# Attention and routed experts on one core: chunk order of a head's sixth step, register reads, two waits and two moved normalisings

**Profile.** The page is one execution under the profiler, slowest core; times in us unless marked ns, Lnnn a source line. Parts: engine busy times, 40 slices in busy tenths (PEclk is TensorE's granted clock), DMA queues, the critical chain, the costliest instruction groups (busy, mean ns, idle before and its releaser), DMA issues. The chain is left out here.

```text
span 2123.6 us, 63298 instructions
## 1 busy us (share of the span) xinstructions
PE 1986.5 (94%) x25468; PEld 1361.5 (64%) x25468; DVE 1552.3 (73%) x2972; ACT 1515.9 (71%) x1981; POOL 1442.5 (68%) x818
## 2 busy tenths in 40 slices
PE   4999999999999999999999999999999998589997
PEld 1566666667666666676666666766666666466765
DVE  8777777776788887777788877777888874645554
ACT  3688878875887777758877777677777776155664
POOL 3588887883888878838878888567888886023332
PEclk8999999999999999999999999999999999799999
DMA  5222222222322222222222222222222221271110
GB/s 187 49 57 62 55 54 61 63 49 65 82 54 55 54 55 54 54 68 74 62 57 55 55 54 55 58 66 63 59 55 54 55 54 34 94 303 36 45 45 24
DMA packets 129586, 140.03 MB, mean 66 GB/s; under 512 B 45570, under 2 KB 94390, under 8 KB 128150
## 3 DMA queue, kind: packets, MB, share of 16 engines
q1 hardware_dynamic: 125557, 126.58, 23.2%
q0 software_dynamic: 3744, 9.39, 1.5%
HBM read 55.15 MB, written 26.15 MB: 38 GB/s over the span
## 5 line engine op out<-in xcount | busy, mean ns | idle before, releaser
L777 POOL TENSOR_TENSOR probs_split<-probs,probs_split 128x1024 f16<-128x1024 f32 x576 | 1223.2, 2136 | 281.1 <-ACT probs_split L882 272.9
L875 ACT ACTIVATE probs<-score 128x1024 f32<-128x1024 f32 (+1 forms) x640 | 655.9, 1025 | 346.4 <-PE score L1216 338.2
L1056 DVE TENSOR_REDUCE max_parts<-aux 128x1 f32<-128x512 f32 x1024 | 685.0, 689 | 92.6 <-PE aux L1216 84.3
L882 ACT ACTIVATE probs_split<-score 128x1024 f16<-128x1024 f32 (+1 forms) x640 | 653.6, 1021 | 0.0
L1326 PE MATMUL acc<-values,probs_split 128*128 128x65 f16 x5120 | 554.4, 193 | 7.6 <-POOL probs_split L777 7.4
L1330 PE MATMUL acc<-values,probs_split 128*128 128x64 f16 x4608 | 519.9, 194 | 0.0
L1331 PE MATMUL acc<-values,probs_split 128*128 128x65 f16 x4608 | 517.8, 192 | 0.0
L1326 PEld LDWEIGHTS acc<-values,probs_split 128*128 128x128 f16 x5120 | 463.7, 97 | 64.0 <-POOL probs_split L777 11.1
L1216 PE MATMUL aux<-k_high,q_both 128*128 128x512 f16 (+1 forms) x1536 | 458.5, 333 | 44.6 <-DVE values L1052 31.2
L1216 PE MATMUL score<-q_both,k_high 128*128 128x512 f16 (+1 forms) x1280 | 484.0, 378 | 2.9 <-DMA q_max<-max_row 2.5
L1216 PE MATMUL score<-q_max,k_low 65*128 65x512 f16 (+1 forms) x1280 | 486.6, 380 | 0.0
(11 more groups left out here) (179 smaller groups left out, 2244.1 us busy)
## 6 DMA issues: line engine op xcount, KB each, us to landing
k_high<-raw SPq DMA_DIRECT2D x128, 147.2 KB, 2.5
q_both<-raw SPq DMA_DIRECT2D x128, 128.0 KB, 2.5
piece_in<-in_L_ffn_W SPq DMA_DIRECT2D x64, 256.0 KB, 3.2
halves<-piece_out SPq DMA_DIRECT2D x128, 128.0 KB, 2.4
k_low<-raw SPq DMA_DIRECT2D x64, 147.2 KB, 2.4
q_max<-raw SPq DMA_DIRECT2D x64, 128.0 KB, 2.5
w<-halves SPq DMA_DIRECT2D x16, 512.0 KB
w<-halves SPq DMA_DIRECT2D x8, 1024.0 KB
```

The lines of the kernel that those rows point to most:

```text
L777: nc.gpsimd.tensor_tensor(out=low[0:r, :], in0=prob(h, j)[0:r, :], in1=high[0:r, :], op=ALU.subtract)\
L875: nc.scalar.activation(prob(h, j)[0:r, :], score[j % 2][0:r, :], ACT.Exp, scale=SCALE)\
L882: nc.scalar.activation(halves(h, j)[0][0:r, :], score[j % 2][0:r, :], ACT.Exp, scale=SCALE)\
L1056: nc.vector.tensor_reduce(max_parts[g % 2][:, t, c:c + 1], bank[:, :], AX.X, ALU.max)\
```

**Timings so far.**

| what | before |
|---|---|
| time, median of 3 runs (lowest to highest) | 2122.85 us (2122.77 to 2123.02) |
| the profiled execution: time, span | 2125.33 us, 2123.6 us |
| busy share PE, DVE, ACT, POOL | 94%, 73%, 71%, 68% |
| mean granted TensorE clock | 0.983 of full speed |
| 60 to 500 us: PE, DVE, ACT, POOL busy of 440 us | 425.5, 330.6, 340.6, 343.5 us |

**Task.**

```python
# x (4, 1024, 256), ctx (4, 154, 256), 16 heads of 64, 8 experts of 256 -> 1024 -> 256, all float32
lat = layer_norm(layernorm(x), ln_l_g, ln_l_b);  c = layer_norm(ctx, ln_m_g, ln_m_b)
q = lat @ Wq;  k, v = split(concat([c, lat]) @ Wkv)      # 1024 queries, 1178 keys per head
x = x + (softmax(q k^T / 8) v) @ Wout
z = layernorm(x)
s = softmax(z @ Wg + bg);  e = argmax(s)                 # one expert per token
out = x + s[e] * (silu(z @ W1[e] + b1[e]) @ W2[e] + b2[e])
```

**Patch.**

- In the sixth step (index 5) of each head the turn of the maxima and the first "max" chunk come first, and the values' chunk comes behind the second half of the weighing. ScalarE takes the high half of a "v" chunk in the last two places after the step's second exponential instead of between the two.
- The two small copies of the last keys have a semaphore of their own. Maxima chunks wait for the four main copies; the scores of the last key tile wait for the two small ones.
- GpSimd's first low halves of weights wait until the first two groups of rows are normalised. VectorE takes the second group's statistics and the first normalising ahead of the copy of the layer norm's parameters. ScalarE does one square root of one column before its first real one.
- The normalised rows for the gate in heads 4 to 11 of a batch are made by ScalarE with a scale and a shift instead of by VectorE; VectorE makes the shifts once per batch.
- TensorE reads each sorted tile's expert number once, instead of reading two of them again at the start of every group of four tiles.

```diff
-MAIN_PARTS = 6
+MAIN_PARTS = 4
+TAIL_PARTS = 2
 # STEPS
-    ("", "v", "turn", "first"),
+    ("", "turn", "first", "v"),
     ("first", "", "first", ""),
 # SyncE, arrange
-                    sp.dma_start(copies(keys)[half, 1:COPIES, :], tail_of(raw[0])).then_inc(arranged, 16)
+                    sp.dma_start(copies(keys)[half, 1:COPIES, :], tail_of(raw[0])).then_inc(tails_arranged, 16)
 # GpSimd
+            pool.wait_ge(z_ready, 2)
             for i in range(3):
                 weight_low(i, slice(0, SOON))
 # ScalarE
             act.wait_ge(ones_ready, 1)
+            nc.scalar.activation(std[:, 0, NT - 1:NT], eps_col[:, :], ACT.Sqrt)
             root(0)
...
-                    for chunk in BESIDE[h][j]:
-                        if chunk and chunk[0] == "v":
-                            value_high(chunk)
+                    early, late = [[c for c in BESIDE[h][j][at:at + 2] if c and c[0] == "v"] for at in (0, 2)]
+                    for chunk in early:
+                        value_high(chunk)
                     if of < HEADS:
                         high_half(of, jj)
+                    for chunk in late:
+                        value_high(chunk)
+                    if gated_beside(h) and j == NORM_STEP:
+                        gate_rows(*gated_beside(h))
...
+            def gate_rows(b, t):
+                act.wait_ge(x2_shifted, b + 1)
+                nc.scalar.activation(g_rows[t % 2][:, :], x2_keep[:, t, :], ACT.Identity,
+                                     scale=gate.stat[:, b * NT + t, INVERSE:INVERSE + 1], bias=x2_shift[:, t:t + 1])\
+                    .then_inc(g_rows_ready, 1)
 # VectorE
             statistics(0)
+            statistics(1)
+            normalise(0)
             dve.wait_ge(ln_turned, 1)
             nc.vector.tensor_copy(ln_cols[:, :], aux[0][:, 0:8]).then_inc(ln_ready, 1)
-            statistics(1)
-            normalise(0)
             normalise(1)
...
                         at_least(dve, arranged, MAIN_PARTS * 16 * g)
+                        at_least(dve, tails_arranged, TAIL_PARTS * 16 * g)
...
                         if t == 0 and j == RSTD_STEP:
                             inverse(b, range(NT))
-                        if j == NORM_STEP:
-                            normalise_rows(b, t)
+                            ns = slice(b * NT, b * NT + NT)
+                            dve.wait_ge(x2_rstd_ready, ns.stop)
+                            nc.vector.scalar_tensor_tensor(out=x2_shift[:, :], in0=gate.stat[:, ns, MEAN], scalar=-1.0,
+                                                           in1=gate.stat[:, ns, INVERSE], op0=ALU.mult, op1=ALU.mult)\
+                                .then_inc(x2_shifted, 1)
 # TensorE, scores
+                if j == JT - 1 and i == 0:
+                    pe.wait_ge(tails_arranged, TAIL_PARTS * 16 * (h + 1))
 # TensorE, experts
+            experts_of = {0: expert_of(0, 0)}
...
+            experts_of[1] = expert_of(0, 1)
             def step(i, u):
-                if u == 0:
-                    experts_of[0], experts_of[1] = expert_of(i, 0), expert_of(i, 1)
...
                     if c == BANK:
                         turn(i, u + 2)
-                        if u + 2 <= OWN and exists(i, u + 2):
-                            experts_of[u + 2] = expert_of(i, u + 2)
+                        if exists(i, u + 2):
+                            experts_of[k + 2] = expert_of(i, u + 2)
```

More of the change, by code:

```diff
@@ L403, in attention @@
         x2_std = sb("x2_std", [P, TT], F32)
+        x2_shift = sb("x2_shift", [P, NT], F32)
         g_rows = [sb(f"g_rows{i}", [P, D], F32) for i in range(2)]
@@ L451, in attention @@
         arranged = sem("arranged")
+        tails_arranged = sem("tails_arranged")
         low_arranged = sem("low_arranged")
@@ L479, in attention @@
         g_rows_ready = sem("g_rows_ready")
+        x2_shifted = sem("x2_shifted")
         def group_of(group):
@@ L1807, in _ @@
             turn(0, 1)
-            e = expert_of(0, 0)
+            experts_of = {0: expert_of(0, 0)}
             for c in range(KF):
-                upward(0, 0, e, c)
-            experts_of = {}
+                upward(0, 0, experts_of[0], c)
+            experts_of[1] = expert_of(0, 1)
             def step(i, u):
                 more = exists(i, u + 1)
-                if u == 0:
-                    experts_of[0], experts_of[1] = expert_of(i, 0), expert_of(i, 1)
+                k = number(i, u)
                 for c in range(KF):
                     if more:
-                        upward(i, u + 1, experts_of[u + 1], c)
-                    downward(i, u, experts_of[u], c)
+                        upward(i, u + 1, experts_of[k + 1], c)
+                    downward(i, u, experts_of[k], c)
                     if c == BANK:
                         turn(i, u + 2)
-                        if u + 2 <= OWN and exists(i, u + 2):
-                            experts_of[u + 2] = expert_of(i, u + 2)
+                        if exists(i, u + 2):
+                            experts_of[k + 2] = expert_of(i, u + 2)
             tile_steps(step)
```

**Estimate beforehand.** The prediction took TensorE to bound the heads, with only its waits to be taken back there. Its terms, 18 + 1 + 3 + 1 + 3 = 26 us less, gave 2097 us, between 2083 and 2110.

**Outcome.** Change in run time: -1.8%.

The changed kernel took 2084.21 us (median of 4 runs, 2083.05 to 2085.67) beside 2122.82 us before: 38.6 us less, a ratio of 0.9818 (95% interval 0.9801 to 0.9835). The mean granted TensorE clock is 0.982, before 0.983.

What follows compares the result with a forecast made beforehand.

Steps and rivals of the forecast that it cites:

- The turn of the maxima comes first and does not wait: Sixth step of each head: the turn needs the negated maxima, there at 987.47 us, so it should not wait.
- Of 31.2 us of waits for the values 18 go: Heads: the sixth step's new order takes back 18 of 31.2 us that TensorE waits for VectorE's low half.
- the two sides: Sixth step: values end 1.5 us of TensorE work before bank's need; ScalarE about 2 us after first exponential, halves 0.8-1.1 more.
- about 0.4 us of wait stays in each of the 24 heads with gate rows: Heads where ScalarE also makes gate rows ahead of the sixth step: about 0.4 us of wait for the values stays.
- Gate rows off VectorE, 1 to 2 us: Heads: gate rows leave VectorE, which is not the bound, for at most 1 to 2 us; 1 in the sum.
- Prologue, 3 and 1 us: Prologue: first five normalisings earlier and alone, about 3 us; two transfers fewer before first maxima, about 1 of 6.5 us wait.
- Experts read once, 3 us: Last stage: reading experts once takes most of 3.3 us of waits, counted as 3 us.
- The strongest way to the other side: Heads: late values delay ScalarE's next exponential and scores' banks; 64 waits of 0.7 us, about 2130 us; slower overall: chance 0.04.
- The sum of 26 us: Whole kernel: values 18, gate rows 1, prologue 3 and 1, experts 3 make 26 us less, so 2097 us.

**Why the prediction was right, and where its terms were off.**

The main cause of the 38.6 us is the new order of the sixth step. A values' chunk leaves its PSUM bank only after ScalarE has taken the high half and VectorE the low half, and TensorE stood in nearly every head until that bank was free. With the old order alone put back, and with it ScalarE's old place for these values between the two exponentials, the kernel took 2125.1 us beside 2124.1 before, and TensorE's waits for the low halves were 40.0 us instead of 3.8. ScalarE's new place is the smaller part: with the new order and the old place the kernel was still 32.6 us faster than before.

The prediction named this wait, the direction and the place. 2084.2 us lies in its range of 2083 to 2110, but only 1.2 us from the end: the forecast of 2097 was 13 us too high, since three of its terms were too small. Point by point:

- The turn of the maxima comes first and does not wait. That held: in one head it started 0.29 us after the negated maxima were there, and the trace has one wait for them, in the prologue, 0.9 us as before.
- Of 31.2 us of waits for the values 18 go. This term was mis-sized: 27.4 went. What it said of the two sides held. ScalarE reaches the values 1.95 us after the first exponential starts (about 2 us were forecast), and in one head the low half is done 0.10 us before TensorE wants the bank, so the sides do nearly meet. The step that failed is the one behind it, that about 0.4 us of wait stays in each of the 24 heads with gate rows, 9.6 us in all: there TensorE's matmuls waited 1.0 us in two waits. Another 3.6 us were left out of the 18 with no row behind them. How small the margin is shows one place earlier: with the values third and ScalarE behind both exponentials the waits were 59.1 us and the kernel took 2138.9 us; with ScalarE between them, 13.4 us and 2093.5 us. (The prediction has the values' chunk made at 987.77 us; that is when it starts, it ends at 988.60. No term of the sum uses it.)
- Gate rows off VectorE, 1 to 2 us. Also mis-sized: with the gate rows back on VectorE about 4 us were lost, and the heads were 5.5 us longer. In the new order VectorE has the turned maxima to copy right behind that place, and a row of 1.70 us in front of the copy gave 7.2 us of waits. In the old order the same move costs time: with the old order, ScalarE's old place for the values and the rows on ScalarE, the heads took 9.4 us more than before the change, and 8.0 us of added waits for the values lie in the stretches with gate rows. The two parts are not a sum of two terms.
- Prologue, 3 and 1 us. The first score came 2.5 us earlier in the trace, so this was somewhat too much. Of it 1.8 us are the earlier turning of the rows (14.53 instead of 16.32), and the first maxima, which wait for four copies instead of six, came 2.5 us earlier (37.61 instead of 40.07). No run took these apart.
- Experts read once, 3 us. Mis-sized: the stretch fell by 8.1 us, and with the reads put back the kernel was 5 to 6 us slower. The prediction counted only the 3.3 us of waits that the profile calls "issue". Another 7.4 us, which it puts down to ScalarE, went with the reads and returned with them (8.3 us).

The strongest way to the other side, late values that push ScalarE's next exponential until the scores' banks come free late in every head, did not happen: in one head ScalarE stood idle for 0.71 us in front of that exponential, and in the whole run TensorE waited for ScalarE once before a head's scores, 0.3 us. Its price does not follow from its terms either: 64 waits of 0.7 us are 45 us, and 2097 with these is 2142, not 2130.

The sum of 26 us against 38.6 measured is thus 9 us short in the values, some 3 in the gate rows and 2 to 5 in the experts, less 1 to 2 in the prologue; single parts and the whole agree only to a few us, since the kernel before itself read 2122.8, 2124.1 and 2125.7 us in three sessions.

**What to carry to other kernels.**

When a chunk passes two engines before its bank comes free, its price depends on three times: when the producer ends, when the next engine's slot comes up, and how much work the producer has before it wants the bank again; the later of the first two counts, so place the chunk and the slot together. A wait ascribed to an engine that works in a steady rhythm may be a coincidence: look whether the weight load before the waiting matmul is idle for "issue", and what the queue reads there. A part that is worth a few us in the new order may cost as much in the old one, so undo parts from the changed kernel and do not add up what each would be worth alone.

**What the runs showed of the hardware.**

VectorE's normalising of 128 x 256 float32 with two column scalars took 0.41 us where GpSimd was idle and 1.69 us in the heads, where GpSimd is busy most of the time with elementwise work of 2.13 us. In the prologue before the change one such instruction shows the block:

```profile
16.30 1.15 POOL L759 TENSOR_TENSOR wqk<-att_rows,wqk 128x512 f16<-128x512 f32 x1 [1.48 <-ACT wqk L807]
...
16.41 1.19 DVE L990 TENSOR_SCALAR att_rows<-att_rows,mean_var,rstd 128x256 f32<-128x256 f32 x1
```

GpSimd's instruction starts first and ends at 17.45; VectorE's lasts until 17.60 instead of about 0.34 us (1.70 us for five when GpSimd does not work). The Trainium skill says in "SBUF — State Buffer", section "SBUF: two separate sides", that VectorE and GpSimd share a pair of ports under an exclusive lock when VectorE works in a mode that uses two ports or reads two SBUF inputs, and that whichever comes second is blocked for the other's whole instruction. These rows agree as far as one instruction can show it: VectorE's ends 0.15 us behind GpSimd's. The rows do not show in which mode VectorE worked.

Two register reads in a row at a group start held TensorE's weight loads for 1.38 us and its matmuls for 0.99 us, at 0.3 us of load each; a single read in the middle of a tile left no gap above 0.4 us in the waits after the change.
